# Four rounds of four units instead of six of two or three, on three PSUM buffers, in a graph network layer

## The edit

The six runs become four rounds of four units. A round is: the small products ahead (only in rounds 0 and 2), three edge products, the small products within, the fourth edge product, the sum of the round before. The small products get new places, and with them the copies of ScalarE and the steps of VectorE; the transpose of n1 and the GELU behind it move into the first round of the next group and around its start. The operations and their shapes stay, as do the buffers.

```diff
-RUNS = ((0, 3), (3, 6), (6, 8), (8, 11), (11, 14), (14, 16))
-RUN_LAG = 1
+ROUNDS, ROUND = 4, 4
...
# GpSimd, select_weights
-                    pool.wait_ge(sum_done, (k - 2).run_count(5))
+                    pool.wait_ge(sum_done, (k - 2).round_count(3))
# ScalarE
-                act.wait_ge(sum_done, k.run_count(3 * pair + 2))
+                act.wait_ge(sum_done, k.round_count(2 * pair + 1))
...
                 for u in range(UNITS):
-                    if k.exists():
-                        edge_gelu(k, u)
-                    if u == 1 and (k - 1).exists():
-                        copy_messages(k - 1, 1)
-                    if u == 3 and (k + 2).exists():
-                        copy_abT(k + 2)
-                    if u == 5:
+                    if u == 7:
                         (wait for rT_full, copy_mT(k - 1), copy_rT(k + 1))
+                    if u == 15 and (k - 1).exists():
+                        node_gelu(k - 1)
+                    if k.exists():
+                        edge_gelu(k, u)
+                    if u == 1 and (k + 2).exists():
+                        copy_abT(k + 2)
+                    if u == 3 and (k - 1).exists():
+                        copy_messages(k - 1, 1)
                     if u == 10 and k.exists():
                         copy_messages(k, 0)
                     if u == 11 and (k + 2).exists():
                         copy_ab(k + 2, p[:])
-                    if u == 13 and (k - 1).exists():
-                        node_gelu(k - 1)
# VectorE
-                    if u == 1 and (k - 2).exists():
+                    if u == 5 and (k - 2).exists():
                         finish(k - 2)
                     if u == 10:
                         (node_sum(k - 1), variance(k + 2))
-                        node_stats(k - 1)
                     if u == 11:
-                        node_mean(k - 1); first_guess(k + 2)
+                        node_stats(k - 1); first_guess(k + 2); node_mean(k - 1)
# TensorE
-                for run, (first, end) in enumerate(RUNS):
-                    (edge products first to end)
-                    run 0: node_output(k - 2)
-                    run 1: feature_products(k + 2)
-                    run 2: transpose_messages(k - 1), transpose_r(k + 1)
-                    run 3: node_hidden(k - 1), variances(k + 2)
-                    run 4: node_products(k + 2)
-                    run 5: transpose_n1(k - 1)
-                    weighted_sum(of, run_of)      # the run before
+                def products_ahead(r):
+                    r 0: transpose_n1(k - 2)
+                    r 2: transpose_messages(k - 1), transpose_r(k + 1)
+                def products_within(r):
+                    r 0: feature_products(k + 2)
+                    r 1: node_output(k - 2)
+                    r 2: node_hidden(k - 1), variances(k + 2)
+                    r 3: node_products(k + 2)
+                for r in range(ROUNDS):
+                    products_ahead(r)
+                    for u in range(ROUND * r, ROUND * r + ROUND):
+                        if u == ROUND * r + ROUND - 1:
+                            products_within(r)
+                        if k.exists():
+                            u_product(k, u)
+                    if r >= 1 and k.exists():
+                        weighted_sum(k, r - 1)
+                    elif r == 0 and prev.exists():
+                        weighted_sum(prev, 3)
```

More of the change, by code:

```diff
@@ L82, in unit_count, with round_count @@
         return self.unit(u) + 1
-    def run_count(self, r):
-        return self.c * len(RUNS) + r + 1
+    def round_count(self, r):
+        return self.c * ROUNDS + r + 1
 def schedule(iteration):
@@ L519, in iteration @@
                 for u in range(UNITS):
-                    if k.exists():
-                        if u == 0 and k.c == 0:
-                            act.wait_ge(ones_done, 1)
-                        edge_gelu(k, u)
-                    if u == 1 and (k - 1).exists():
-                        copy_messages(k - 1, 1)
-                    if u == 3 and (k + 2).exists():
-                        copy_abT(k + 2)
-                    if u == 5:
+                    if u == 7:
                         if (k + 1).exists():
@@ L534, in iteration @@
                             copy_rT(k + 1)
+                    if u == 15 and (k - 1).exists():
+                        node_gelu(k - 1)
+                    if k.exists():
+                        if u == 0 and k.c == 0:
+                            act.wait_ge(ones_done, 1)
+                        edge_gelu(k, u)
[3 more added lines that the diff above has]
+                        copy_messages(k - 1, 1)
                     if u == 10 and k.exists():
@@ L675, in iteration @@
                         scale(k, u)
-                    if u == 0 and k.c == 0:
+                    if u == 5 and k.c == 0:
                         dve.wait_ge(fold_full, 1)
@@ L688, in iteration @@
                             variance(k + 2)
+                    if u == 11:
                         if (k - 1).exists():
                             node_stats(k - 1)
-                    if u == 11:
+                        if (k + 2).exists():
+                            first_guess(k + 2)
                         if (k - 1).exists():
@@ L694, in iteration @@
                             node_mean(k - 1)
-                        if (k + 2).exists():
-                            first_guess(k + 2)
             schedule(iteration)
@@ L745, in u_product, with weighted_sum @@
                 last.then_inc(u_full, 1)
-            def weighted_sum(k, run):
-                if run == 0:
+            def weighted_sum(k, r):
+                if r == 0:
                     pe.wait_ge(wsel_done, k.count())
-                if run == 3:
+                if r == 2:
                     pe.wait_ge(ms_done[0], k.count())
-                elif run == 0 and (k - 1).exists():
+                elif r == 0 and (k - 1).exists():
                     pe.wait_ge(ms_done[1], (k - 1).count())
                 ws = wsel[k.ring(2)][:].rearrange("q t s -> q (t s)")
-                for u in range(*RUNS[run]):
+                for u in range(ROUND * r, ROUND * r + ROUND):
                     pe.wait_ge(g_done, k.unit_count(u))
@@ L806, in _, with fold_weights @@
             pe.wait_ge(gmov_const, 2)
+            def fold_weights():
+                pe.wait_ge(w2_loaded, 16)
+                pe.wait_ge(fold_in, 1)
+                nc.tensor.matmul(p[:, 0:D], w2[:, WE2T:WE2T + D], wn1[:, 1], start=True, stop=True)
+                nc.tensor.matmul(p[:, D:2 * D], w2[:, BE2_BC:BE2_BC + D], wn1[:, 1], start=True,
+                                 stop=True).then_inc(fold_full, 1)
             def iteration(k):
                 nxt, two, prev, old = (k + 1).exists(), (k + 2).exists(), k - 1, k - 2
-                for run, (first, end) in enumerate(RUNS):
[L812 to L828, removed]
+                def products_ahead(r):
+                    if r == 0 and old.exists():
+                        if nxt:
+                            pe.wait_ge(ab_done, (k + 1).count())
+                        transpose_n1(old)
+                    if r == 2:
                         if old.exists():
@@ L833, in iteration @@
                         else:
[L834 to L837, removed]
                             pe.wait_ge(abT_done, (k + 2).count())
-                        elif old.exists():
-                            pe.wait_ge(out_done, old.count())
                         if prev.exists():
@@ L844, in iteration @@
                             transpose_r(k + 1, p[:, 256:384])
-                    if run == 3:
+                def products_within(r):
+                    if r == 0 and two:
+                        if old.exists():
+                            pe.wait_ge(g2_done, old.count())
+                        elif k.c == 0:
+                            pe.wait_ge(ve_done, 2)
+                        else:
+                            pe.wait_ge(ab_done, (k + 1).count())
+                        feature_products(k + 2)
+                    if r == 1:
+                        if two:
+                            pe.wait_ge(abT_done, (k + 2).count())
+                        if k.c == 0:
+                            fold_weights()
+                        if old.exists():
+                            node_output(old)
+                    if r == 2:
                         if prev.exists():
@@ L853, in iteration @@
                             variances(k + 2, p[:, 256:384])
-                    if run == 4 and two:
+                    if r == 3 and two:
                         if prev.exists():
@@ L858, in iteration @@
                         node_products(k + 2, p)
[L859 to L864, removed]
-                        weighted_sum(of, run_of)
+                for r in range(ROUNDS):
+                    products_ahead(r)
```

(10 more changed lines are left out.)

## What the kernel has to compute

```python
def _mlp(x, W1, b1, g, beta, W2, b2):
    h = x @ W1 + b1
    mu = jnp.mean(h, axis=-1, keepdims=True)
    var = jnp.var(h, axis=-1, keepdims=True)
    h = (h - mu) * jax.lax.rsqrt(var + LN_EPS) * g + beta
    h = jax.nn.gelu(h, approximate=False)
    return h @ W2 + b2
b, n, d = slots.shape                                  # 128, 64, 128
ei = jnp.broadcast_to(slots[:, :, None, :], (b, n, n, d))
ej = jnp.broadcast_to(slots[:, None, :, :], (b, n, n, d))
edge_out = _mlp(jnp.concatenate([ei, ej], axis=-1), We1, be1, ge, bge, We2, be2)
w = adjacency * (1.0 - jnp.eye(n, dtype=slots.dtype))
messages = jnp.einsum('bij,bijd->bid', w, edge_out)
node_input = jnp.concatenate([slots, messages], axis=-1)
return slots + _mlp(node_input, Wn1, bn1, gn, bgn, Wn2, bn2)
```

## Where the time went without the edit

| | |
|---|---|
| time, median of 3 | 737.57 us |
| profiled execution | 738.96 us, span 736.7 us, granted TensorE clock 0.985 |
| TensorE matmuls busy | 695.7 us, 94% |
| TensorE weight loads busy | 558.5 us, 76% |
| VectorE busy | 658.8 us, 89% |
| ScalarE busy | 611.1 us, 83% |
| GpSimd busy | 471.3 us, 64% |
| chain that ended last | TensorE 76%, VectorE 17%, issue 4%, DMA 2%, ScalarE 1% |
| loads of gmov from store_ab | 512 KB: 5.4 us, 256 KB: 5.8 us to landing |

### One profiled run, no edit

One profiled execution on the slowest core, in us unless ns is written; L12 is line 12 of the kernel. 1 busy time (PEld: TensorE's weight loads), 2 busy tenths in 40 slices (PEclk: granted clock), 3 DMA queues, 4 the chain that ended last, 5 costly groups with the idle time before them and its releaser, 6 DMA issues.

```text
span 736.7 us, 25703 instructions
## 1 busy us (share of the span) xinstructions
PE 695.7 (94%) x10916; PEld 558.5 (76%) x10916; DVE 658.8 (89%) x811; ACT 611.1 (83%) x774; POOL 471.3 (64%) x832
## 2 busy tenths in 40 slices
PE   4499999999999999999999999999999999999995
PEld 3377777778777778787777877778777777787773
DVE  5689999999999999999999999999899989999994
ACT  4488888888888888888888888888888888888893
POOL 4836677666667766667766666776656776666612
PEclk9699999999999999999999999999999999999998
DMA  5857777776766876677777676687667587766630
GB/s 179 183 135 153 153 166 169 173 172 149 159 153 153 184 173 158 141 160 162 167 177 168 153 157 150 159 181 175 155 143 166 133 187 174 169 148 138 148 71 15
DMA packets 176306, 114.39 MB, mean 155 GB/s; under 512 B 54848, under 2 KB 165440, under 8 KB 176192
## 3 DMA queue, kind: packets, MB, share of 16 engines
q1 hardware_dynamic: 176192, 112.75, 67.8%
HBM read 81.27 MB, written 31.46 MB: 153 GB/s over the span
## 4 chain that ended last, share of the span: by engine, by line
PE 76%; DVE 17%; issue 4%; DMA 2%; ACT 1%; POOL 0%; SPq 0%; POOLq 0%
PE up L742 29%; PE msg L762 29%; DVE z L618 14%; PE p L723 3%; PE p L705 2%; PE p L706 2%; PE p L778 2%; PE p L779 2%; PE p L712 2%; PE p L710 2%; DVE outs L608 1%; PE p L771 1%; PE p L785 1%; DMA select<-in_pattern 1%; DMA lsta<-store_s 0%
## 5 line engine op out<-in xcount | busy, mean ns | idle before, releaser
L618 DVE TENSOR_TENSOR z<-up,rwa 128x1024 f32<-128x1024 f32 x512 | 599.1, 1218 | 55.3 <-PE up L742 55.3
L493 ACT ACTIVATE g<-z 128x1024 f32<-128x1024 f32 x512 | 539.9, 1062 | 101.9 <-DVE z L618 87.5
L742 PE MATMUL up<-gmov,lsta 114*128 114x512 f32 x1024 | 302.1, 421 | 21.6 <-DVE z L618 13.0
L762 PE MATMUL msg<-g,wsel 128*32 128x129 f32 x8192 | 267.1, 276 | 1.4 <-ACT ms L475 0.7
L742 PEld LDWEIGHTS up<-gmov,lsta 114*128 114x128 f32 x1024 | 182.7, 196 | 96.7 <-issue 41.2
L762 PEld LDWEIGHTS msg<-g,wsel 128*32 128x32 f32 x8192 | 214.0, 110 | 35.6 <-issue 22.2
L401 POOL TENSOR_TENSOR vpe<-mv,eps 128x2 f32<-128x2 f32 x32 | 6.3, 197 | 182.1 <-DVE mv L601 182.1
L345 POOL TENSOR_TENSOR nt<-nt,ve 128x128 f32<-128x128 f32 x93 | 43.0, 462 | 7.3
L329 POOL TENSOR_TENSOR ab_hl<-ab,ab_hl 128x512 fp32r<-128x512 f32 x32 | 41.5, 1297 | 2.6
L346 POOL TENSOR_TENSOR nt<-newton_c,nt 128x128 f32<-128x128 f32 x93 | 37.3, 401 | 7.3
L344 POOL TENSOR_TENSOR nt<-y 128x128 f32<-128x128 f32 x93 | 37.5, 403 | 4.9
(11 more groups left out here) (107 smaller groups left out, 677.0 us busy)
## 6 DMA issues: line engine op xcount, KB each, us to landing
gmov<-store_ab SPq DMA_DIRECT2D x64, 512.0 KB, 5.4
xin<-in_xw SPq DMA_DIRECT2D x32, 576.0 KB, 7.0
store_ab<-ab_hl SPq DMA_DIRECT2D x32, 512.0 KB, 3.8
gmov<-store_ab SPq DMA_DIRECT2D x64, 256.0 KB, 5.8
store_s<-s_hl SPq DMA_DIRECT2D x32, 256.0 KB, 2.6
lsta<-store_s SPq DMA_DIRECT2D x128, 64.0 KB
out_x<-outs SPq DMA_DIRECT2D x32, 128.0 KB, 4.5
store_r<-rT SPq DMA_DIRECT2D x32, 64.0 KB, 1.8
```

The lines of the kernel that those rows point to most:

```text
L493: nc.scalar.activation(g[:, slot, :, 0:D], z[:, slot], ACT.Gelu).then_inc(g_done, 1)
L618: nc.vector.tensor_tensor(z[:, u % Z_RING], up[k.unit(u) % U_RING][:], rv.unsqueeze(2).to_broadcast([128, TILES, D]), ALU.mult).then_inc(z ...
L742: last = nc.tensor.matmul(up[n % U_RING][:, 4 * par:4 * par + 4, :].rearrange("q t f -> q (t f)"), selector[:, h], gmov[pair][0:K_ROWS, 2 ...
L762: last = nc.tensor.matmul(msg[32 * c:32 * c + 32, 0:D + 1], ws[:, at0:at0 + 32], g[:, u % Z_RING, tile, 0:D + 1], start=(u % 8 == 0 and tl ...
```

## Expected

TensorE, with VectorE close behind, was taken to bound the kernel. Per group, -0.34 (sums) - 0.65 (PSUM waits) + 0.45 (handovers) gave about -0.5 us, times 32 about -16 us: 722 us, range 707 to 740.

## Timing with the edit

The kernel now needs 4.7% more time.

The changed kernel takes 773.75 us, the median of 4 runs (770.74 to 783.41), where the kernel before took 738.0 us beside it. The ratio is 1.047, 95% interval 1.043 to 1.051: 4.7% slower. The run of 783.41 us was in a slower state, and the ratio leaves it out. The forecast was 722 us, faster.

What follows compares the result with a forecast made beforehand.

Steps and rivals of the forecast that it cites:

- the group's pace: In the steady part a group of 16 units takes 21.7 us, set by TensorE with VectorE close behind.
- the way to the other side: Next group's edge-operand loads issued some 2 us later land late, or handovers cost 1.2 us per group; 745 us; slower 0.21.
- The fixed cost of a sum: Message sums: four of four units replace six of two or three; fixed 0.17 us each, saving about 0.34 us per group.
- The wait for a free PSUM buffer: Small product inside a round gives VectorE time to free the fourth edge product's buffer; saves 0.5 to 0.8 us per group.
- The handovers: On TensorE, the three-and-one split and new switches between small product, edge product and sum cost 0.3 to 0.5 us extra.

## Afterwards

### Why the prediction was wrong

**The cause of the slowdown.** In 30 of 32 groups TensorE stood still until the operands of the group's first edge products had landed: 46.2 us in sum. The operand that it waited for was lsta, the last of these loads; the first edge product starts 0.09 us after its last landing in all 31 groups after the first. The group's operands come by two gmov loads and two lsta loads, in this order, and they were late because SyncE issued them behind the store and reload of r, a dependence that only the program's order makes. With these loads put ahead of r the changed kernel went from 773.75 to 740.56 us. With a fifth input buffer besides it took 712.83 us. The fifth buffer alone took 778.17 us, so the issue time of the operands' loads is the main cause, and the input's is the next in line, which bites only once the first is mended and was in part the mending's own doing.

**Why the kernel before did not have it.** From the issue of the second gmov load to the last landing of lsta both kernels took the same time, 7.8 us (median). The kernel before issued that load 8.8 us before TensorE was through with its earlier work, and only 3 groups waited; with these loads put ahead of r it gained just 1.9 us. In the changed kernel the lead was 6.6 us. Both ends moved. The issue stayed bound to the copy of r, which ScalarE makes around the sixth to eighth unit of the group: it starts 9.5 us after the group's first edge product before, and 10.7 us (median) after it in the changed kernel. And TensorE is through with a group's other work 20.9 us after its start in place of 21.8. The gaps differ because landings do: the seven gaps above 2.2 us all stand behind a store of r that took 3.0 to 3.7 us to land, where the median is 1.9 (one more such store was followed by a gap of 1.1). So the groups became uneven, 21.6 to 25.5 us in the steady part, where they had been 21.7 us almost without exception.

**The clock.** A gap of 3 us was followed by some 3 us at the 1.2 GHz level. Eight groups ran at a granted clock of 0.93, and TensorE's work in them ended 12.5 us later in sum than at the median of all groups. The mean clock over the whole execution agrees: 0.965 over 771.8 us means 54 us at the lower level (twice 0.035 of the span), against 26 us (0.982 over 712.7 us) in the kernel with both mendings, the loads ahead of r and the fifth input buffer. An estimate from these is that 28 us more at half speed cost at most 14 us. With the 46.2 us of gaps this makes about 60 us, and the spans of these two differ by 59.1. The split is estimated; no run separated the clock from the gaps.

**The step that failed.** The forecast took the group's pace from TensorE and VectorE alone, came to 0.5 us less per group, and put the loads of the next group at nothing in its sum. It did name late loads, but as the way to the other side, with a chance of 0.21 for all that is slower, and at 745 us. The mechanism named there was right, and so was its shift of some 2 us: lsta was issued 1.9 us later after a group's start (16.4 against 14.5 us, medians). The price was wrong. It counted 5.8 us, the landing of gmov, where lsta, issued behind it, was complete only after 7.8 us; that left a slack of 1.0 us before the change and not of 3. Against a lead of 6.6 us it makes 1.2 us short in the median, with landings that scatter to the longer side: 46.2 us of gaps and about 13 us of clock, where 745 us allowed for some 7 us in all.

**What held.** The terms of the sum were right in kind:

- The fixed cost of a sum. A sum of 64 products takes 1.90 us from its start to the next product, so four of them take 7.60 us, against 7.90 for the six before: 0.30 us saved per group, 0.34 forecast.
- The wait for a free PSUM buffer. The weight loads waited 25.7 us in 550 and wait 2.3 us in the kernel with both mendings: 0.9 us less per group, 0.5 to 0.8 forecast. Part of such a wait runs under the matmul before it; the waits of the matmuls themselves went from 9.6 to 0.2 us, which is 0.4 us per group. So the saving lies between 0.4 and 0.9 us. That it hangs on the small product inside a round is shown: with that product put behind the fourth edge product, the kernel with the loads ahead of r took 770.61 us in place of 740.56.
- The handovers. The group of the kernel with both mendings is 0.93 us shorter. With the savings above, the handovers and all other new costs come to at most 0.3 us by difference, and perhaps to nothing, where 0.3 to 0.5 was forecast. They weren't measured by themselves.

So the change of order on TensorE is worth more than the 2% forecast, once the transfers keep up: with both mendings the kernel is 3.5% faster, of which the order of the loads alone gave 0.25% in the kernel before. As it stood it cost 4.7%. A fifth input buffer in the kernel before wasn't run; its trace shows no wait of TensorE for the input from 100 to 650 us.

**What stays open.** Why single stores and loads take up to 2 us longer to land isn't shown, nor why the clock fell behind some gaps and not behind others as long. Whether an earlier copy of r would have been enough, with the order of the queue kept, wasn't tried.

### What to carry to other kernels

Before a group of work is made shorter or its small steps are moved, write down for each transfer when it is issued, what it waits for in its queue, and when its data is wanted. The smallest of these leads limits the gain. It has to cover the last transfer that the work waits for, and its long landings rather than the median. A queue that issues in program order passes every wait on to the transfers behind it, so loads that depend on nothing near them belong ahead of a store and reload pair. And when one late transfer is mended, look at which one now stands behind it: here the mending moved the wait to the input load, and only both together showed what the change was worth.

### What the runs showed of the hardware

- The first edge product of a group started 0.09 us after the last landing of its operands in all 31 groups of the changed kernel. That landing was lsta's, of a load of 64 KB, a median of 1.9 us behind the larger gmov loads issued just before it. A view that names the load of a wait can name an earlier one.
- Landing times depend on what else is under way: the 64 KB store of r landed in 1.9 us (median) in the changed kernel, and in 4.8 us when it was issued behind the gmov and lsta loads.
- A gmov load of 256 KB had medians of 5.8 to 6.8 us in these kernels, but single ones took up to 12.6 us, in the fastest kernel of all, where the waits put down to gmov came to 1.0 us of 550.
- After a gap of 3 us the granted clock fell with a delay: it still was 1.00 during the gap, 0.60 in the second microsecond of work after it, then 0.50 for two. The cost in clock falls on the work that follows, 1.4 to 1.7 us in each of the eight groups in which it fell.
